# Dense sums turned ahead of the erasing, the first scatter ahead of the x products, and one-hots in four instructions

### Which function is being tuned?

```python
def layer0(x, adj, msg_w, msg_b, upd_w, upd_b, ln_w, ln_b):     # x 2048x128, adj 2048x2048
    s = x @ msg_w[:, :128].T
    d = x @ msg_w[:, 128:].T
    messages = gelu(s[:, None, :] + d[None, :, :] + msg_b)
    agg = einsum('ijd,ij->id', messages, adj)
    new = concatenate([x, agg], -1) @ upd_w.T + upd_b
    h = gelu(new) + x
    return (h - mean(h)) / sqrt(var(h) + eps) * ln_w + ln_b

x1 = layernorm(x + layer0(x, adj, ...))
y = einsum('kni,kio,k->no', chebyshev_terms(adj, x1), theta, coeff)   # hops: adj @ term, four times
x2 = layernorm(x1 + y)                                                # two more layers follow
```

### Which lines change?

- The turning of the dense sums (TensorE) and their copies (VectorE) move from behind the erases of quarters 2 and 3 to ahead of them.
- The turned update weights are copied (ScalarE) one gelu earlier and to where the weights were loaded, and the x product of quarter 1 goes ahead of the last spilled scatter on TensorE.
- Then come the dense scatter of quarter 0, the x product of quarter 0 (which needs three erases instead of four), and the other three scatters between the following operations.
- ScalarE adds the norm's bias to x for all four quarters ahead of the gelus of new features. The bias is loaded with the update weights. TensorE turns the biased second quarter ahead of the first hop instead of behind its first part.
- The low parts of the adj rows and the one-hots of the rows are each made in four VectorE instructions of 512 columns instead of one of 2,048 columns.
- The loop over further batches, which is skipped here, is changed to match.

```diff
@@ -259,7 +259,7 @@
         row_sum = slot(7)[:, 72:72 + STEP]
         rows_minus, rows_f = slot(7)[:, 80:80 + NT], slot(7)[:, 96:97]
         sT_sel, agg_sel = [slot(7)[:, PT * k:PT * k + PT] for k in (1, 5)]
-        updw_in, uT = picks[:, 16:16 + 2 * PT], slot(7)[:, 1664:1920]
+        updw_in = uT = picks[:, 16:16 + 2 * PT]
         lnw_rows, xbT = slot(7)[:, 1408:1536], slot(5)
         newT, h_rows, x1_rows = slot(1), as_rows(slot(2)), as_rows(slot(6))
 
@@ -427,9 +427,9 @@
             sp.wait_ge(s_picked, sum(k <= SPLIT_JOB for k in TILE_JOBS))
             sp.dma_start(updw_in, upd_w).then_inc(s_w2, 16)
             sp.dma_start(updb_col, column_of(upd_b)).then_inc(s_w2, 16)
+            sp.dma_start(lnb_col, column_of(ln_b)).then_inc(s_w2, 16)
             sp.wait_ge(s_scat, spill_count(len(GROUPS)))
             sp.dma_start(lnw_rows, ln_w.partition_broadcast(PT)).then_inc(s_lnw, 16)
-            sp.dma_start(lnb_col, column_of(ln_b)).then_inc(s_lnw, 16)
 
             sp.wait_ge(s_dense, 1)
             sp.wait_ge(s_ladd, NQ)
@@ -739,7 +739,7 @@
 
             def turn_update_weights():
 
-                pe.wait_ge(s_w2, 32)
+                pe.wait_ge(s_w2, 48)
                 pe.wait_ge(s_aggc, NJ)
                 pe.transpose(psum[:, 5, 2 * PT:3 * PT], updw_in[:, 0:PT], eye)
                 pe.transpose(psum[:, 5, 3 * PT:4 * PT], updw_in[:, PT:2 * PT], eye).then_inc(s_utp, 1)
@@ -766,6 +766,8 @@
                             ins = pe.matmul(psum[:, NQ * k + q, :], selector[:, k, :],
                                             adj_parts[:, BANK * q:BANK * q + BANK], start=True, stop=True)
                         ins.then_inc(s_bc, 1)
+                hold(pe, s_dsum, first_row(b) + steps * STEP)
+                turn_sums().then_inc(s_dtr, 1)
 
             def turn_sums():
 
@@ -779,12 +781,14 @@
 
             def finish_batch(b):
 
-                hold(pe, s_ut, 1)
-                hold(pe, s_dsum, first_row(b))
-                turn_sums().then_inc(s_dtr, 1)
                 hold(pe, s_dcp, b)
                 for q in range(NQ):
                     scatter_dense(q).then_inc(s_dout, 1)
+
+            def x_product(q):
+
+                pe.matmul(psum[:, 4 + q, :], uT[:, 0:PT], xT[:, BANK * q:BANK * q + BANK], start=True, stop=True,
+                          skip_group_check=True)
 
             for n in range(STEPS - 1):
                 for k in SPILL_JOBS:
@@ -828,8 +832,11 @@
             turn_update_weights()
             spread_half(3, 0)
             spread_half(3, 1)
+            pe.wait_ge(s_ut, 1)
+            x_product(1)
             scatter_spilled(NJ - 1, (1,))
             pe.wait_ge(s_red, 2 + STEP)
+            turn_sums().then_inc(s_dtr, 1)
 
             with pe.If(batches != 1):
                 with pe.Fori(1, batches) as b:
@@ -837,21 +844,13 @@
                     pick_nodes(b)
                     pick_s(b)
                     dense_batch(b)
-
-            def x_product(q):
-
-                pe.matmul(psum[:, 4 + q, :], uT[:, 0:PT], xT[:, BANK * q:BANK * q + BANK], start=True, stop=True,
-                          skip_group_check=True)
+                x_product(1)
 
             pe.wait_ge(s_dense, 1)
-            turn_sums().then_inc(s_dtr, 1)
-            pe.wait_ge(s_ut, 1)
-            pe.wait_ge(s_erased, NQ)
+            hold(pe, s_dcp, batches)
+            scatter_dense(0).then_inc(s_dout, 1)
+            pe.wait_ge(s_erased, NQ - 1)
             x_product(0)
-            x_product(1)
-            hold(pe, s_dcp, batches)
-            for q in range(NQ):
-                scatter_dense(q).then_inc(s_dout, 1)
 
             def new_feats(q):
 
@@ -885,17 +884,22 @@
                     ins = pe.transpose(psum[:, 4 + q, PT * j:PT * j + PT], xbT[:, PT * t:PT * t + PT], eye)
                 ins.then_inc(s_xbp, 1)
 
+            scatter_dense(1).then_inc(s_dout, 1)
             new_feats(0)
             h_of_x(0)
+            scatter_dense(2).then_inc(s_dout, 1)
             new_feats(1)
+            scatter_dense(3).then_inc(s_dout, 1)
             h_of_new(0)
             x_with_bias(0)
             x_product(2)
             new_feats(2)
+            pe.wait_ge(s_erased, NQ)
             x_product(3)
             new_feats(3)
             h_of_x(1)
             h_of_new(1)
+            x_with_bias(1)
 
 
             turn = [0]
@@ -929,7 +933,6 @@
                     if g == NQ - 1:
                         ins.then_inc(s_hopp, 1)
                 if g == 0:
-                    x_with_bias(1)
                     for q in range(2, NQ):
                         h_of_x(q)
                         h_of_new(q)
@@ -1468,13 +1471,19 @@
             def split_rows(b):
 
                 hold(ve, s_ahi, b + 1)
-                ve.tensor_tensor(adj_parts[RB:PT, :], adj_raw[RB:PT, :], adj_parts[RB:PT, :].bitcast(fp32),
-                                 ALU.subtract).then_inc(s_alo, 1)
+                for q in range(NQ):
+                    part = slice(BANK * q, BANK * q + BANK)
+                    ins = ve.tensor_tensor(adj_parts[RB:PT, part], adj_raw[RB:PT, part], adj_parts[RB:PT, part].bitcast(fp32),
+                                           ALU.subtract)
+                ins.then_inc(s_alo, 1)
                 ve.tensor_scalar(rows_minus, tile_start, -1.0, rows_f, ALU.mult, ALU.add).then_inc(s_minus, 1)
                 hold(ve, s_minus, b + 1)
                 hold(ve, s_alo, b + 1)
-                ve.tensor_tensor(sel_hot[:, :, :], rows_minus.rearrange("p (t o) -> p t o", o=1).to_broadcast([PT, NT, PT]),
-                                 iota_1.rearrange("p (o r) -> p o r", o=1).to_broadcast([PT, NT, PT]), ALU.is_equal).then_inc(s_shot, 1)
+                for q in range(NQ):
+                    ins = ve.tensor_tensor(sel_hot[:, TPQ * q:TPQ * q + TPQ, :],
+                                           rows_minus[:, TPQ * q:TPQ * q + TPQ].rearrange("p (t o) -> p t o", o=1).to_broadcast([PT, TPQ, PT]),
+                                           iota_1.rearrange("p (o r) -> p o r", o=1).to_broadcast([PT, TPQ, PT]), ALU.is_equal)
+                ins.then_inc(s_shot, 1)
 
             def reduce_half(j, a):
 
@@ -1496,6 +1505,10 @@
                         hold(ve, s_bc, row + 1)
                         ve.tensor_tensor_reduce(dense_msgs[k], dense_msgs[k], flat[:, N * k:N * k + N], 1.0, 0.0,
                                                 ALU.mult, ALU.add, row_sum[:, j:j + 1]).then_inc(s_red, 1)
+                hold(ve, s_dtr, b + 1)
+                copy_sums()
+                hold(ve, s_selr, b + 1)
+                low_sums().then_inc(s_dcp, 1)
 
             def copy_sums():
 
@@ -1507,11 +1520,7 @@
 
             def finish_batch(b):
 
-                hold(ve, s_dtr, b)
                 hold(ve, s_shot, b)
-                copy_sums()
-                hold(ve, s_selr, b)
-                low_sums().then_inc(s_dcp, 1)
                 for q in range(NQ):
                     hold(ve, s_dout, b * NQ + q + 1)
                     part = aggT[:, BANK * q:BANK * q + BANK]
@@ -1552,6 +1561,10 @@
             add_spilled(SPILL_JOBS[-1], (0,))
             reduce_half(3, 1)
             add_spilled(SPILL_JOBS[-1], (1,))
+            ve.wait_ge(s_dtr, 1)
+            copy_sums()
+            ve.wait_ge(s_selr, 1)
+            low_sums().then_inc(s_dcp, 1)
             ve.wait_ge(s_sadd, spill_count(len(GROUPS)))
             erase_flagged((2, 3))
             ve.wait_ge(s_erased, NQ)
@@ -1564,17 +1577,12 @@
                     take_messages(b)
                     split_rows(b)
                     dense_batch(b)
-            hold(ve, s_dtr, batches)
-            hold(ve, s_shot, batches)
-            copy_sums()
-            hold(ve, s_selr, batches)
-            low_sums().then_inc(s_dcp, 1)
             for q in range(NQ):
                 hold(ve, s_dout, batches * NQ + q + 1)
                 part = aggT[:, BANK * q:BANK * q + BANK]
                 ve.tensor_tensor(part, part, psum[:, q, :], ALU.add).then_inc(s_ladd, 1)
 
-            ve.wait_ge(s_lnw, 32)
+            ve.wait_ge(s_lnw, 16)
 
             def in_bank(bank, t):
 
@@ -1977,11 +1985,9 @@
             batches = ac.value_load(loop_counts[0:1, NB:NB + 1], min_val=1, max_val=NB)
             gelu_half(2, 1)
             gelu_half(3, 0)
+            ac.wait_ge(s_utp, 1)
+            ac.activation(uT, psum[:, 5, 2 * PT:4 * PT], ACT.Copy).then_inc(s_ut, 1)
             gelu_half(3, 1)
-
-            ac.wait_ge(s_utp, 1)
-            ac.wait_ge(s_scat, spill_count(len(GROUPS)))
-            ac.activation(uT, psum[:, 5, 2 * PT:4 * PT], ACT.Copy).then_inc(s_ut, 1)
 
             def dense_batch(b):
                 steps = steps_of(ac, b)
@@ -2019,8 +2025,9 @@
 
             ac.wait_ge(s_dense, 1)
             ac.wait_ge(s_bc, STEP)
-            ac.wait_ge(s_lnw, 32)
-            x_with_bias(0)
+            ac.wait_ge(s_w2, 48)
+            for q in range(NQ):
+                x_with_bias(q)
```

(3 more changed lines are left out.)

### What does the profiler show before the change?

The page is one execution under the profiler, slowest core; times in us unless marked ns, Lnnn a source line. Parts: engine busy times, 40 slices in busy tenths (PEclk is TensorE's granted clock), DMA queues, the critical chain, the costliest instruction groups (busy, mean ns, idle before and its releaser), DMA issues.

```text
span 998.0 us, 15654 instructions
## 1 busy us (share of the span) xinstructions
PE 851.2 (85%) x5557; PEld 589.7 (59%) x5558; DVE 627.7 (63%) x2344; ACT 523.9 (52%) x920; POOL 226.1 (23%) x289
## 2 busy tenths in 40 slices
PE   6566576674787899999999999999899999999995
PEld 5456565563685455544545444444677777777774
DVE  5998798879966661110110112346788989898985
ACT  3877687764746420000000004124688888888885
POOL 1777767777774000000000000003000000000000
PEclk9575667555677799999999999999999999999998
DMA  5343334542322115423323400001820101010101
GB/s 188 130 128 105 110 110 134 123 108 48 93 57 69 36 43 189 127 76 113 116 83 117 125 23 14 10 0 43 178 77 25 43 22 45 22 44 23 44 2 44
DMA packets 32287, 77.00 MB, mean 77 GB/s; under 512 B 7504, under 2 KB 15056, under 8 KB 29776
## 3 DMA queue, kind: packets, MB, share of 16 engines
q1 hardware_dynamic: 25152, 60.77, 19.7%
q0 software_dynamic: 7056, 15.22, 6.6%
HBM read 60.23 MB, written 10.49 MB: 71 GB/s over the span
## 4 chain that ended last, share of the span: by engine, by line
PE 56%; DVE 15%; ACT 10%; issue 9%; POOL 7%; DMA 3%; SPq 0%; ACTq 0%; DVEq 0%; POOLq 0%
PE psum L962 19%; POOL pool_high L537 7%; PE psum L978 6%; PE psum L1144 4%; PE psum L1156 4%; DVE masked_scores L1771 4%; ACT masked_scores L2150 3%; PE psum L927 3%; PE psum L1130 3%; PE psum L688 3%; PE psum L630 2%; PE psum L915 2%; DMA pool_high<-d_rows_dram,column 2%; ACT diag L1940 2%; DVE pool_low L1310 1%
## 5 line engine op out<-in xcount | busy, mean ns | idle before, releaser
L537 POOL DMA_INDIRECT pool_high<-d_rows_dram,column x216 | 212.3, 983 | 96.6 <-issue 61.9
L962 PE MATMUL psum<-adjT,pool_low 128*128 128x512 f32 x384 | 166.3, 592 | 0.0
L1144 PE MATMUL psum<-ident,masked_scores 128*128 128x128 f32 x1024 | 130.3, 276 | 10.2 <-ACT pool_high L2146 5.7
L2150 ACT ACTIVATE masked_scores<-masked_scores,pool_high 128x2048 f32<-128x2048 f32 x64 | 128.6, 2010 | 16.8 <-DVE pool_high L1771 16.5
L688 PE MATMUL psum<-diag,pool_high 128*128 128x128 f32 x324 | 75.0, 409 | 66.0 <-ACT pool_high L1947 61.9
L1144 PEld LDWEIGHTS psum<-ident,masked_scores 128*128 128x128 f32 x1024 | 113.8, 140 | 26.2 <-ACT pool_high L2146 8.1
L962 PEld LDWEIGHTS psum<-adjT,pool_low 128*128 128x128 f32 x384 | 72.3, 190 | 87.5 <-issue 87.5
L688 PEld LDWEIGHTS psum<-diag,pool_high 128*128 128x128 f32 x324 | 65.7, 302 | 74.4 <-ACT pool_high L1947 47.8
L1656 DVE SCALAR_TENSOR_TENSOR pool_low<-psum,pool_low 128x512 f32<-128x512 f32 x12 | 8.3, 692 | 157.2 <-PE psum L962 157.2
L2006 ACT ACTIVATE pool_low<-psum 128x512 f32<-128x512 f32 x20 | 11.7, 595 | 169.6 <-PE psum L908 169.6
L1771 DVE CUSTOM_DVE_ANT_0 masked_scores<-psum,penalties_in 128x1024 f32<-128x1024 f32 x64 | 78.5, 1226 | 27.1 <-PE psum L1130 26.6
(11 more groups left out here) (308 smaller groups left out, 1517.3 us busy)
## 6 DMA issues: line engine op xcount, KB each, us to landing
pool_high<-in_adj_dram SPq DMA_DIRECT2D x16, 1024.0 KB, 5.0
pool_high<-in_adj_dram SPq DMA_DIRECT2D x32, 512.0 KB, 5.0
penalties_in<-penalties_dram SPq DMA_DIRECT2D x16, 512.0 KB, 3.4
penalties_dram<-penalties_low SPq DMA_DIRECT2D x16, 256.0 KB, 2.3
penalties_dram<-penalties_high SPq DMA_DIRECT2D x16, 256.0 KB, 4.9
pool_high<-d_rows_dram,column POOLq DMA_INDIRECT x216
k_stack<-qk_parts SPq DMA_DIRECT2D x8, 256.0 KB, 5.0
q_stack<-q_high SPq DMA_DIRECT2D x8, 192.0 KB, 4.3
```

Source lines behind the costliest of these rows:

```text
L537: gp.indirect_dma_start(out=gath[:, u % RING, j, :], out_offset=None, in_=d_rows, in_offset=bass.IndirectOffsetOnAxis(ap=column_for(n)[:, ...
L962: ins = pe.matmul(psum[:, 4 + n % 2, :], term_rows[k - 1][:, m, :], adjT[:, m, BANK * q:BANK * q + BANK], start=m == 0, stop=m == NT - 1)
L1144: ins = pe.transpose(psum[:, 4 + n % 3, PT * j:PT * j + PT], masked[:, i % MASKS, PT * m:PT * m + PT], eye)
L2150: ac.activation(masked[:, i % MASKS, :], masked[:, i % MASKS, :], ACT.Exp, scale=-1.0, bias=row_min[:, i % 4, 1:2], accum_out=den[:, t, h: ...
```

### What were the times without the change?

| what | value |
| --- | --- |
| time, median of 3 runs | 998.61 us (998.08 to 998.98) |
| the profiled execution's own time | 999.73 us |
| its span in the trace | 998.0 us |
| granted TensorE clock, mean | 0.88 of full speed |
| TensorE matmul (PE) busy | 851.2 us, 85% |
| VectorE (DVE) busy | 627.7 us, 63% |
| ScalarE (ACT) busy | 523.9 us, 52% |
| GpSimd (POOL) busy | 226.1 us, 23% |

### Faster or slower?

The kernel needs nearly the same time, 0.44% less.

The changed kernel takes 993.72 us (median of 4 runs, 992.82 to 994.72) against 998.35 us for the kernel before in the same runs: 4.6 us less, a ratio of 0.9956 with a 95% interval of 0.9944 to 0.9968. Run again later beside others it took 994.48 us (10 runs, 992.90 to 1000.40) against 998.49 us, a ratio of 0.9976 (0.9956 to 0.9995). The profiled execution took 994.72 us, with a span of 993.0 us.

The account below looks back on a forecast made before the run. Bound, at about 309 to 357 us, by a hand-over between engines rather than one engine's work; 1.5 + 0.9 - 0.4 = 2.0 us, plus 0.7 us of clock gain, makes 2.7 us: 995.9 us, range 993.6 to 997.9.

Parts of the forecast that it names:

- 2.0 us for the new order: Around the dense scatters and first hop part: 1.5 us and 0.9 us won, less 0.4 us for the split instructions.
- The first rows of h: Ahead of the first new features: one x product off the path, 1.9 us, less 0.4 us, so 1.5 us sooner.
- The early turn of the biased second quarter: At the first hop part: turning this quarter while TensorE waits for normalised rows wins 0.9 us, not the full 2.4.
- Four instructions for one: Ahead of the first dense reduction: two VectorE instructions of 2.29 us become four each, costing 0.2 us per set, 0.4 together.
- The clock in the first hop part: Eight hop instructions lose 1.7 us to the low clock; 0.7 us counted as won if shorter idle keeps it high.
- The other side: Early x product delays dense sums and erases by 1.7 us, and the clock's rise likewise: 999.2 us; slower given 0.06.

### Why was the prediction right in sum, and where a step failed?

The prediction was 995.9 us with a range of 993.6 to 997.9, from 2.0 us for the new order and 0.7 us as a weighed part of a clock gain. The kernel came out at 993.72 us, and at 994.48 us when it was run again. Direction and range held, the range by 0.1 us in the first comparison, and that in part by luck: in the profiles the clock gave 1.7 us more at a place that the change leaves alone. The order was sized about right; in the profiles the clock is the larger part of the miss.

**Main cause.** About 2 to 3 us of the 4.0 to 4.6 come from the new order; the rest fits TensorE's clock. With TensorE kept busy through its idle ahead of the first hop part and ahead of the second layer's hops, which held the clock high there in both profiles, the old order took 995.54 us and the new one 993.42, 2.1 us less. In those profiles the way from ScalarE's copy of the dense adj rows to the long hop part was 47.16 and 44.32 us, 2.8 us less. The bounds of the two measured ratios overlap (0.9961 to 0.9983 and 0.9938 to 0.9971), so the two times alone bound it loosely; the stages of the traces carry it. The 2.8 us still hold what the low clock costs in the x products, which neither filling reached.

**The first rows of h, 1.5 us sooner: right, 2.0 in the profiles.** The prediction took one of the two x products, at the low clock, off the path (1.9 us) and charged 0.4 us for two scatters in the way and for the delay of the last spilled scatter. From the start of the last dense reduction to the first statistics of h the profiles show 12.16 us before and 10.19 after. Within that, the way from the x products to the first new features fell by 2.4 us, from 4.93 to 2.50: one product is gone from it, and the first dense scatter and VectorE's addition of it now lie ahead of the other product or beside it. The two scatters in the way cost 0.23 us each, which is the charge. The delay did not come: the early product took 1.02 us at the high clock and was over before the addition that the spilled scatter waits for had ended. With the early x product alone put back the stretch was 11.19 us in one trace, which would make that product worth 1.0 us and the rest of the new order the other 1.0. The whole gain is borne out by more traces than the split: four executions of the old order show 11.98 to 12.16 us, six of the new one 9.68 to 10.32 five times (once with 0.89 us of added work taken off) and 12.46 once, where the granted clock was 0.50 from 332 to 336 us.

**The early turn of the biased second quarter, 0.9 us: right, 1.2.** VectorE's 2.4 us of waiting were not won in full, as forecast, since TensorE's other turns set the time. With only the bias part put back, the stretch from the first turned rows to the long hop part was 10.15 us instead of 8.97; with only the bias part added to the old order it was 10.67 instead of 11.85. Both are 1.18 us. By the rows, three things went from this stretch: the turning itself (0.45 us), TensorE's second wait for normalised rows (2.9 us of waiting in two, the longer 2.3), and a part of the four turns behind it, which took 0.44 instead of 0.66 us.

**Four instructions for one, 0.4 us lost: right in four traces, 0.5 in the profiles.** The four took 2.5 us where one had taken 2.29, twice, ahead of the dense reductions: from the copy of the adj rows to the last of them 16.7 to 17.0 us in four traces with one instruction, 17.1 to 17.3 us in four with four. Three more with four instructions took 18.0 to 18.1, with a granted clock of 0.50 from 316 to 322 us, where the other eight traces show it at 1.00 again from 321 us on. No kernel undid the four instructions alone, so it is not shown how much of these differences is theirs, nor whether they make that low clock more likely.

**The clock in the first hop part, 0.7 us "if the shorter idle keeps it high": this step failed.** It was 1.70 us in the profile after, eight instructions in 3.43 us for 5.13, but not for that reason. With the old idle of 2.3 us the eight took 5.13 us in the kernel before and 3.44 in the new order with the bias part put back. With the new idle of 1.9 us they took 3.43 in the changed kernel, 5.13 in the old order with the bias part alone, 5.13 with the early x product put back, and 4.92 in the changed kernel itself in another execution. Only where the idle was filled to 0.6 us or less was the clock high without exception, in three profiles. To weigh the gain was right; to tie it to 0.4 us of idle was wrong. What did decide it stays open. The Trainium skill's page "TensorE: Matmul & The Clock Gate", under "What's actually happening", says that the interval over which activity is watched runs free of the kernel's start, so that the point of transition varies from run to run. The two executions of the changed kernel, 3.43 and 4.92 us, agree with it.

**What the sum left out.** The same lottery goes on where the change does nothing. The first 32 instructions of the second layer's hops, behind a wait of 3.4 us, took 15.67 us in the profile before and 13.97 in the profile after, and up to 16.98 in other orders. These 1.7 us are in the 5.0 us between the two spans (998.0 and 993.0), and are not the change's doing in any way that a run here shows. So the sum of the profiles is 0.51 lost ahead of the dense reductions, 1.97 and 1.18 won by the order, 1.70 and 1.70 by the clock, together 6.04; 0.51 us was lost upstream of the change and 0.53 behind, which leaves the 5.0.

**The other side.** Slower, at 999.2 us, by the early product's delay, did not come. The new order without the early product took 998.93 us, though, 4.5 to 5 us more than with it. In its one profile the order explains 1.0 us of that, and the low clock cost 1.7 us in the first hop part and 3.0 us in the second layer's hops. Filling the idle of the old order in the first place alone won 1.7 us there and came out at 999.57 us, 2.5 us being lost later on in its profile.

**Left open.** Filling both idles won 3.0 us in the kernel before (998.49 to 995.54) and 1.1 us in the changed one (994.48 to 993.42). So the changed kernel seems to lose less to the clock over many runs. Whether its order makes that so, or the draw of these runs, is not settled. For the order speaks that small changes to it cost far more than their work: the early product put back took 998.93 us, 0.89 us of added turns 999.23, and 2.6 us of added hop products 1001.40, and no rule for it came out of their traces. The mean granted clock does not settle it either: it was 0.880 in the profile before and 0.879 in the profile after, although the clock gave 3.4 us at the two places named, and it was 0.878 over 69 runs of the kernel before and 0.879 over 14 of the changed one.

### What carries over to other kernels?

Move work out of a hand-over into a wait that another engine already causes: a product of 1.02 us inside a wait held nothing up there, and one product fewer stood on the path. Price such a change stage by stage, between two events of one trace, since executions of one kernel here lay up to 7.5 us apart and an order that wins 1.2 us can be measured as no gain. Where an engine's clock can fall in an idle, treat that idle as a risk with a price and not as a gain to be had by shortening it a little; filling it with overwritten work in both versions is a way to measure what the order alone is worth.

### What did the runs show of the hardware that was not expected?

- An idle of 1.9 us ahead of the same eight instructions was followed by the high clock in one execution of a kernel and by the low one (4.92 us for 3.43) in another; an idle of 2.3 us was followed by either as well (5.13 us and 3.44, in two kernels). Behind 3.4 us of waiting the loss was between 0.2 and 3.2 us (13.97 to 16.98 us, where 32 such instructions elsewhere in the traces take 13.75).
- A clock gain in one place did not last: in the profile with the first idle filled, 1.70 us were won there and 2.5 us lost behind.
- GpSimd's issue of an indirect DMA ran longer while VectorE worked on one long instruction. These are timeline rows of the kernel before:

```profile
308.45 0.94 POOL L537 DMA_INDIRECT pool_high<-d_rows_dram,column  x1 [0.30 <-issue]
308.57 2.29 DVE L1471 TENSOR_TENSOR adj_parts<-pool_low,adj_parts 64x2048 fp32r<-64x2048 f32 x1
309.69 1.99 POOL L537 DMA_INDIRECT pool_high<-d_rows_dram,column  x1 [0.30 <-issue]
...
311.38 2.29 DVE L1476 TENSOR_TENSOR rows_one_hots<-pool_high 128x2048 fp32r<-128x2048 f32 x1 [0.26 <-DVE pool_high L1473]
311.98 2.51 POOL L537 DMA_INDIRECT pool_high<-d_rows_dram,column  x1 [0.30 <-issue]
```

The two long issues ended 0.82 us after the VectorE instruction beside them. The three other traces of the old order show the same (2.00 to 2.16 and 2.50 to 2.51 us). With the two instructions in four each, the last two issues took 0.96 and 0.94 us and the last one ended at 312.54 instead of 314.49. Nothing waited for it, so it won no time here. The Trainium skill's page "SBUF — State Buffer", under "SBUF: two separate sides", says that VectorE and GpSimd share a pair of ports, which the one that starts first holds for its whole instruction, and counts among VectorE's such instructions those with two SBUF inputs, these only against a GpSimd operation that reads SBUF. The two long issues agree with it. The first issue does not: it began ahead of VectorE's first long instruction, ran beside it for 0.82 us, and VectorE took its 2.29 us all the same.
